# VectorE's steps interleaved in a convolution, layer norm and routed-expert kernel

### Which function is being tuned?

```python
x = x + _L0_xattn_ref(ctx_2048, ctx_2048, _layernorm(x), ssm_kernel, D, 8)
x = x + _L0_ffn_ref(_layernorm(x), router_w, Wa, Wb)
# _L0_xattn_ref, per head:
kv = jnp.einsum('bhil,bhjl->bijhl', k_, v_)                 # all pairs of 8 channels
y = jnp.fft.irfft(jnp.fft.rfft(kv, n=2*L) * jnp.fft.rfft(ssm_kernel, n=2*L), n=2*L)[..., :L]
out = jnp.einsum('bijhl,bhil->bjhl', y + kv * D[None, None, None, :, None], q_)
# _L0_ffn_ref, per row:
router_logits = x / norm @ router_w
rw, selected_experts = jax.lax.top_k(softmax(router_logits), 2)   # rw then sums to 1
out = out + combine[:, e, None] * (x @ Wa[e] @ Wb[e])       # over the 8 experts
```

### What does the change do?

`sum_pairs`, the choices, slots, arguments, shares, lengths, the table's steps and the lone own products become functions of one step each, and VectorE's loop puts one long operation, then at most a few short steps (`small(s, n)`), in turn. `products` and `q_sums` are each cut into their two instructions. TensorE's `ranks` moves from before unit 2 to behind unit 4 and unit 5 follows it. The start is reordered too: the taps and skips are one transfer on SyncE's queue, ScalarE's first moments and GpSimd's first scale cover heads in smaller groups, GpSimd does one power ahead of time, and expert weights are loaded over eight slots instead of four. From slot 19 ScalarE's second tail copy stands behind its first evacuation.

```diff
 
+            sp.dma_start(taps_mem[:, P:PAD + 1], taps).then_inc(s_taps, 16)
             load_x(0)
             sp.dma_start(cst[:, 0:K_UP], consts[:, 0:K_UP]).then_inc(s_first, 16)
             load_c_row(0)
             load_c(0)
+            sp.wait_ge(s_padd, 1)
+            sp.dma_start(padded, kp).then_inc(s_padw, 16)
             load_x(1)
+            sp.wait_ge(s_padw, 16)
+            load_toeplitz(0)
+            load_c_row(1)
             load_c(1)
-            load_c_row(1)
             sp.dma_start(wr[:], w_r.rearrange("(c p) e -> p c e", p=P)).then_inc(s_wr, 16)
             sp.dma_start(cst[:, K_UP:NK], consts[:, K_UP:NK]).then_inc(s_const, 16)
             load_x(2)
-            load_x(3)
-            sp.wait_ge(s_padw, 16)
             load_x_turned(0)
-            for h in range(4, 8):
+            for h in range(3, 8):
                 load_x(h)
...
-                n = s - 3
-                if 0 <= n < NB:
+                n, inner = divmod(s - 3, 2)
+                if 0 <= n < NB and inner == 0:
                     sp.dma_start(wa[:, :, n, :], w_a[:, n * P:(n + 1) * P, :].rearrange("e p n -> p e n")).then_inc(s_wa, 16)
+                elif 0 <= n < NB:
                     part = slice(2 * n, 2 * n + 2)
                     sp.dma_start(wb[:, part], w_b[part].rearrange("e p n -> p e n")).then_inc(s_wb, 16)
...
-            pool.wait_ge(s_set, 2)
+            nc.gpsimd.memset(rstd1[:, 0:1], 1.0).then_inc(s_set, 1)
+            pool.wait_ge(s_set, 3)
+            power(shift1[:, 0:1], rstd1[:, 0:1], s_set)
+            pool.wait_ge(s_set, 4)
             scale1(0, 1, 1)
-            scale1(1, 4, 2)
+            scale1(1, 2, 2)
...
-            act.dma_start(kp[:, P:PAD], taps).then_inc(s_taps, 16)
-            act.dma_start(skips[:], skip).then_inc(s_taps, 16)
-            act.wait_ge(s_padd, 1)
-            act.dma_start(padded, kp).then_inc(s_padw, 16)
             moments1(0, 0)
-            act.wait_ge(s_padw, 16)
-            act.dma_start(toep[:, 0, :], bass.AP(padded.tensor, 1, [[1, P], [1, L]])).then_inc(s_t[0], 16)
             norm_q(0)
             q_out(0)
-            for h in range(1, 4):
-                moments1(h, 1)
+            moments1(1, 1)
             norm_q(1)
+            for h in range(2, 4):
+                moments1(h, 2)
             for s in range(END):
-                if 1 <= s <= H:
+                if 1 <= s < opens(0):
                     copy_tails(s - 1, 1)
                 evacuate(s, 0)
                 evacuate_all(s, 0)
+                if opens(0) <= s <= H:
+                    copy_tails(s - 1, 1)
...
                 experts(s, 1)
                 through_all(s, 1)
-                if s % QUAD == 1 and 0 <= (s - 5) // QUAD < NSQ:
-                    ranks((s - 5) // QUAD)
                 if this:
                     convolve(s, 2)
...
                 if this:
                     convolve(s, 4)
+                routed = s % QUAD == 1 and 0 <= (s - 5) // QUAD < NSQ
+                if routed:
+                    ranks((s - 5) // QUAD)
+                    convolve(s, 5)
                 if back:
                     turn_x2(s - 1)
                     logits(s - 1)
                 experts(s, 3)
                 through_all(s, 3)
-                if this:
+                if this and not routed:
                     convolve(s, 5)
                 experts(s, 4)
...
-            def sum_pairs(h, i):
-
-                first = SUMS * (2 * h + i)
+            def sum_pairs(h, i, k):
+
+                done = SUMS * (2 * h + i) + k
                 w = wt[:, HALVES[i]]
                 own, rolled = spaced(w, TAIL, STRIP), spaced(w, TAIL - B, STRIP - B)
                 rest = w[:, :, W0:WREC].rearrange("p n (d c) -> p n d c", d=3)
-                dve.wait_ge(s_wt, NU * h + NU // 2 * (i + 1))
-                dve.wait_ge(s_tail, 2 * (2 * h + i + 1))
-                nc.vector.tensor_tensor(rolled, own, rolled, ALU.add).then_inc(s_sum, 1)
-                dve.wait_ge(s_sum, first + 1)
-                dve.wait_ge(s_xt, 16 * (h + 1))
-                nc.vector.tensor_tensor(rest, rest, rolled, ALU.add).then_inc(s_sum, 1)
-                dve.wait_ge(s_sum, first + 2)
-                nc.vector.tensor_tensor(w[:, :, W0:W4], w[:, :, W0:W4], w[:, :, W4:WX], ALU.add).then_inc(s_sum, 1)
-                dve.wait_ge(s_sum, first + 3)
-                if h and i == 0:
-                    dve.wait_ge(s_lg, h)
-                nc.vector.tensor_tensor(x2t[:, HALVES[i]], w[:, :, W0:W4], w[:, :, WX:WREC], ALU.add).then_inc(s_sum, 1)
-
...
             var_eps(0, 1, dev1, ve1, s_ve1)
-            products(0)
+            near_products(0)
+            far_products(0)
             own_products(0)
-            q_sums(0)
-            dve.wait_ge(s_dev1, 4)
-            var_eps(1, 4, dev1, ve1, s_ve1)
+            near_q_sums(0)
+            far_q_sums(0)
+            dve.wait_ge(s_dev1, 2)
+            var_eps(1, 2, dev1, ve1, s_ve1)
+            weigh(0, 0)
+            weigh(0, 1)
             dve.wait_ge(s_mean, 1)
             nc.vector.scalar_tensor_tensor(wr_c[:], m_ps[:, 0:E].unsqueeze(1).to_broadcast([P, NB, E]), -1.0 / L, wr[:], ALU.mult, ALU.add)\
                 .then_inc(s_wrc, 1)
+
+            def small(s, n):
+
+                q, turn = divmod(s - 4, QUAD)
+                if not 0 <= q < NQ:
+                    turn = None
+                win = window_of_head(QUAD * q) if turn is not None and q < NSQ else None
+                ended = win is not None and QUAD * q + QUAD - 1 == last_head(win)
+                picks = STEPS if q < NSQ else STEPS - 3
+                if s % 2 and 0 <= (s - 3) // 2 < H // 2 and 5 <= n < 8:
+                    lengths((s - 3) // 2, n - 5)
+                if ALONE <= s + 1 < H and 12 <= n < 18:
+                    own_products_alone(s + 1, n - 12)
+                if turn == 0 and n >= 12:
+                    choose(q, n - 12)
+                if turn == 1:
+                    if PLACES - 12 + n < picks:
+                        choose(q, PLACES - 12 + n)
+                    if n in (10, 11) and q < NSQ:
+                        slots(q, n - 10)
+                    if n == 11 and ended:
+                        keep_ends(win)
+                    if n in (13, 14):
+                        arguments(q, n - 13)
+                    if n >= 13 and ended:
+                        make_table(win, n - 13)
+                if turn == 2:
+                    if ended and PLACES - 13 + n < TAB - 1:
+                        make_table(win, PLACES - 13 + n)
+                    elif ended and PLACES - 13 + n < YTAB - 1:
+                        find_outputs(win, PLACES - 12 + n - TAB)
+                    if 12 <= n < 15:
+                        shares(q, n - 12)
+                if s == 0 and n == 14:
+                    dve.wait_ge(s_dev1, 4)
+                    var_eps(2, 4, dev1, ve1, s_ve1)
+                if n == PLACES - 1 and s >= 2 and s % 2 == 0 and s // 2 - 1 < H // 2:
+                    d = s // 2 - 1
+                    dve.wait_ge(s_dev2, 2 * d + 2)
+                    var_eps(2 * d, 2 * d + 2, dev2, ve2, s_ve2)
+                if n == PLACES - 1 and s in BATCHES:
+                    lo, hi = BATCHES[s]
+                    dve.wait_ge(s_dev1, hi)
+                    var_eps(lo, hi, dev1, ve1, s_ve1)
+
             for s in range(END):
-                this, following, quad = s < H, s + 1 < H, (s - 5) // QUAD
-                routed = s % QUAD == 1 and 0 <= quad < NQ
-                if this:
+                this, following, back = s < H, s + 1 < H, 1 <= s <= H
+                if 0 < s < H:
                     weigh(s, 0)
+                small(s, 0)
+                if 0 < s < H:
                     weigh(s, 1)
-                if 1 <= s <= H:
-                    sum_pairs(s - 1, 1)
+                small(s, 1)
+                if back:
+                    sum_pairs(s - 1, 1, 0)
+                small(s, 2)
                 if s + 1 < ALONE:
                     own_products(s + 1)
-                if s % 2 and 0 <= (s - 3) // 2 < H // 2:
-                    lengths((s - 3) // 2)
+                small(s, 3)
+                if back:
+                    sum_pairs(s - 1, 1, 1)
+                small(s, 4)
                 if this:
                     weigh(s, 2)
+                small(s, 5)
+                if back:
+                    sum_pairs(s - 1, 1, 2)
+                small(s, 6)
+                if this:
                     weigh(s, 3)
-                ended = window_of_head(QUAD * quad) if routed and quad < NSQ and QUAD * quad + QUAD - 1 == last_head(window_of_head(QUAD * quad)) else None
-                choosing = s % QUAD == 0 and 0 <= (s - 4) // QUAD < NQ
-                if routed and quad < NSQ:
-                    slots(quad)
-                if ended is not None:
-                    keep_ends(ended)
+                small(s, 7)
+                if back:
```

(236 more changed lines are left out.)

135 lines of the change are left out of this document (60 added, 75 removed).

### What does the profiler show before the change?

How to read it: one execution, slowest core, us unless ns; L and a number is a source line. 1 busy time by engine, 2 the same in 40 slices (tenths; PEclk the granted TensorE clock), 3 DMA queues, 4 the chain that set the end, 5 groups by cost and what they waited for, 6 DMA issues and landing times.

```text
span 709.8 us, 10972 instructions
## 1 busy us (share of the span) xinstructions
PE 640.9 (90%) x3260; PEld 481.7 (68%) x3260; DVE 540.5 (76%) x1078; ACT 337.6 (48%) x877; POOL 178.1 (25%) x184
## 2 busy tenths in 40 slices
PE   3988988888988898789999999999989999999994
PEld 2766766667767677567777778777767766775442
DVE  2799998999999999978888898889887433610147
ACT  4455443444534554255556566455534465564000
POOL 1000053017106303400160006000510077300660
PEclk9999999999999999899999999999999999999998
DMA  8347468226234523764465445444565389984783
GB/s 261 94 133 233 139 187 245 96 84 225 80 96 145 189 91 100 236 185 139 139 239 157 141 137 200 150 141 139 175 219 161 105 300 397 339 288 184 216 285 141
DMA packets 85736, 127.98 MB, mean 180 GB/s; under 512 B 8048, under 2 KB 40432, under 8 KB 85680
## 3 DMA queue, kind: packets, MB, share of 16 engines
q1 hardware_dynamic: 76432, 97.51, 43.2%
q0 software_dynamic: 8960, 29.37, 11.6%
q10 hardware_dynamic: 288, 0.41, 0.3%
HBM read 79.73 MB, written 47.53 MB: 179 GB/s over the span
## 4 chain that ended last, share of the span: by engine, by line
PE 60%; DVE 27%; DMA 6%; issue 5%; SPq 2%; ACT 1%; DVEq 0%; ACTq 0%
PE y L778 25%; PE h_ps L844 8%; PE o_ps L863 7%; DVE weighted L1087 4%; PE y L915 4%; PE y L888 4%; PE xg_ps L826 4%; DVE weighted L1084 4%; DVE pair L1046 2%; DVE qs L1053 2%; PE m_ps L802 2%; DVE weighted L1073 2%; DMA weighted<-in_x_turned_dram 2%; DVE weighted L1089 2%; DVE weighted L1070 2%
## 5 line engine op out<-in xcount | busy, mean ns | idle before, releaser
L778 PE MATMUL y<-pair,toep 128*128 128x320 f32 (+1 forms) x1280 | 345.0, 414 | 18.5 <-DVE weighted L1073 6.8
L778 PEld LDWEIGHTS y<-pair,toep 128*128 128x128 f32 x1280 | 234.1, 193 | 78.4 <-issue 15.8
L487 POOL TENSOR_TENSOR rstd<-ve,minus_half 128x2 f32<-128x2 f32 (+3 forms) x25 | 21.2, 848 | 369.1 <-DVE ve L1009 368.9
L844 PEld LDWEIGHTS h_ps<-wa,xg_turned 128*128 128x128 f32 x560 | 71.1, 193 | 35.3 <-issue 35.3
L1073 DVE TENSOR_TENSOR weighted<-y,qs 128x320 f32<-128x320 f32 x128 | 62.2, 486 | 27.4 <-PE y L778 25.3
L844 PE MATMUL h_ps<-wa,xg_turned 128*128 x560 | 77.1, 281 | 3.4 <-ACT hidden_turned L636 3.1
L512 POOL DMA_INDIRECT sorted_rows<-xn,slot_of x56 | 73.5, 1313 | 23.9 <-issue 14.9
L863 PE MATMUL o_ps<-wb,hidden_turned 128*128 x140 | 73.6, 608 | 0.8 <-ACT hidden_turned L636 0.8
L564 ACT COPY weighted<-weighted 128x288 f32<-128x288 f32 x64 | 28.3, 442 | 91.8 <-DVE weighted L1073 91.8
L1087 DVE TENSOR_TENSOR weighted<-weighted 128x768 f32<-128x768 f32 x64 | 61.3, 958 | 5.9 <-DMA weighted<-in_x_turned_dram 3.7
L1070 DVE TENSOR_TENSOR weighted<-y,qs 128x256 f32<-128x256 f32 x128 | 53.7, 419 | 12.2 <-PE y L778 11.4
(11 more groups left out here) (131 smaller groups left out, 876.5 us busy)
## 6 DMA issues: line engine op xcount, KB each, us to landing
xg<-sorted_rows SPq DMA_DIRECT2D x70, 256.0 KB, 3.6
outputs<-yo SPq DMA_DIRECT2D x70, 256.0 KB, 2.7
c_in<-in_c_t_dram SPq DMA_DIRECT2D x32, 352.0 KB, 4.9
x<-in_x_t_dram SPq DMA_DIRECT2D x32, 256.0 KB, 5.4
weighted<-in_x_turned_dram SPq DMA_DIRECT2D x32, 256.0 KB, 3.3
out_dram<-x SPq DMA_DIRECT2D x32, 256.0 KB, 2.9
toep<-padded_taps SPq DMA_DIRECT2D x31, 256.0 KB, 4.3
sorted_rows<-zeros SPq DMA_DIRECT2D x23, 256.0 KB, 3.9
```

Source lines behind the costliest of these rows:

```text
L778: product = pe.matmul(y_ps[no % YB][:, 0:hi - lo], toep[:, h % 2, (r - n) * P:(r - n + 1) * P], pair[:, h % 2, n, lo:hi], start=(n == 0), ...
L844: product = pe.matmul(h_ps[:, 0:RANK], xgt[:, n * P:(n + 1) * P], wa_flat[:, bass.ds(offsets[t] + n * RANK, RANK)], start=(n == 0), stop=( ...
```

### What were the times without the change?

| what | value |
|---|---|
| time, median of 3 (lowest, highest) | 710.43 us (710.16, 712.32) |
| the profiled execution: time, span | 711.64 us, 709.8 us |
| busy PE, DVE, ACT, POOL | 640.9, 540.5, 337.6, 178.1 us |
| PE `t_ps` (L763) waits for DVE `pair` (L1016), 60 to 320 us | 19.5 us in 16 waits |
| PE `y` (L778) waits for DVE `weighted` (L1073, L1070), 60 to 320 us | 6.0 and 5.9 us |
| start of the products (L1046) in slots 12 and 16 | 201.83 and 261.09 us |
| DVE `weighted` (L1087) waits for the DMA of x_turned | 3.7 us in all |
| PE busy 300 to 400, 400 to 500 us | 96.32, 98.70 us |

### What was predicted before the run?

VectorE was taken to set the pace between about 60 and 300 us, TensorE later. The terms, stage, start, transfer and first tile, summed as 710.4 - 23 - 4 - 2 + 3 = 684 us, range 675 to 696.

### Faster or slower?

The kernel now needs 5.0% less time.

The changed kernel takes 674.77 us (median of four runs, 672.33 to 676.75) against 710.29 us (also four runs): a ratio of 0.9499, 95% interval 0.9451 to 0.9547. The forecast was 684 us, with a range of 675 to 696. The profiled execution took 676.75 us, its span 675.0 us. The page after gives these busy times.

The account below looks back on a forecast made before the run.

Parts of the forecast that it names:

- The rival: Order theory, set for the follow-up runs: TensorE is handed its units sooner; at most 680 us with all waits.
- The stage that VectorE bounds: About 60 to 300 us: parting dependent neighbours cuts the slot from 14.8 to 13.4 to 13.6 us, 23 us over 18 heads.
- The start: Before the first unit is weighed: VectorE waits for two heads' deviations, not four, tap transfers leave ScalarE; about 4 us gained.
- The late x_turned transfer: Spreading the expert weight loads should save some 2 us of this transfer's lateness.
- The first expert tile: Routing table finished a slot later, so this tile may wait 2 to 3 us longer; 3 us charged.
- The late stage: After about 300 us: TensorE is at 96 to 98%, so a faster VectorE brings nothing.
- The strongest way to slower: Spread pair sums and tail copies behind ScalarE's evacuation delay TensorE, 13 heads by 2 us: 714 us; slower 0.03.

### Why the forecast named the cause and undersized the gain

The main cause of the measured outcome is that an independent neighbour starts on VectorE while the operation before it is still finishing. A 256-wide operation that took 0.46 us from start to start ahead of its dependent takes 0.34 us ahead of an independent one, and a step of a few elements 0.07 instead of 0.19 to 0.21 us. With the changed order kept and only the waits behind dependent steps put back, the kernel took 700.06 us instead of 674.77: 25.3 of the 35.5 us gained. With the waits behind long operations alone it took 685.16 us, behind the short steps alone 682.2 us. The rival, that TensorE merely gets its units in a better order, is refuted as the main cause by the run with all these waits, which kept the new order and lost most of the gain. With the dependent steps side by side again, but the early own products, the late ranks and the moved transfers kept and no wait added, the kernel took 704.21 us.

**The stage that VectorE bounds: right.** The forecast parted seven pairs of long operations a head and about 24 short steps in four heads at 0.12 us each, let TensorE limit the slot at 13.4 to 13.6 us, and came to 23 us over 18 heads. From head 1 to head 18 23.5 us were gained in 17 slots, 13.56 us a slot against 14.94. Over four heads the waits give 4.89 of 5.83 us back; what is missing to the 6.3 us of the sum (4 x 0.84 + 2.9) is most likely hidden by TensorE, which is busy 52.05 of 53.44 us. That the size fits so closely is partly luck: over the whole stage the waits give back 17.5 us, the new order and the moved transfers hold the other 6.0, and the waits for the x_turned transfer told below, which were not foreseen, stand against them.

**The start: about right.** Four us were forecast for fewer deviations to wait for and the tap transfers moved; 3.0 were gained up to the second head's products.

**The late x_turned transfer: wrong.** x_turned is the residual that the second pair step adds. Two us were to be saved by spreading the weight loads. By themselves they most likely do save it: with the pair sums in a row again and the weight loads spread, the waits for this transfer were 0.8 us in all, in the kernel before 3.7. But the interleaving costs more than that. The idle time ahead of the operation that adds x_turned rose from 5.9 to 11.2 us, 8.7 of it in four slots, every fourth one (up to 53.06, 108.31, 163.47 and 218.26 us), and TensorE waits 7.8 us in all behind them. The transfer starts when the last pair step of the head before is done and is needed at the second pair step of its own head. Between the two lay 6.7 us before (172.4 to 179.1 us) and lie 5.4 us after (155.1 to 160.5 us). In most slots that is enough (3.0 us from issue to landing at 198.7 us), but the transfer issued at 155.1 us took 8.3 us, and VectorE went on at 163.47 us; those issued at 99.9 and 211.6 us took 8.4 and 6.6 us. In the last three of these slots rows are being scattered to memory meanwhile, and in the second and third expert weights are loaded as well; which of them slows the transfer was not tried. The loss lies inside the 23.5 us.

**The first expert tile: the wait was right, the balance was not.** The forecast charged 3 us, because the spread table is finished a slot later. TensorE does wait longer for the first tile, 5.14 us against 2.86, which is 2.3 us longer, as foreseen (2 to 3). What the forecast left out is that the block of dependent table steps that used to keep TensorE from its next unit for 3.71 us has gone: the two slots together are 0.7 us shorter.

**The late stage: the step that failed.** "Later TensorE is at 96 to 98% and a faster VectorE brings nothing" put the whole stretch at zero. It gained 7.6 us: 1.9 us from head 20 to 29, 5.0 us from head 29 to 31 and 0.7 us to the end. The percentages were those of 300 to 500 us, and even there the idle rest held waits that could be ended; the largest gain lies mostly behind them, from 484 to 528 us, where TensorE was busy for 40.27 of 43.78 us, 92%. One wait of 2.69 us before head 30's first unit came of VectorE's blocks for the second table and the own products, and TensorE's granted clock from 520 to 525 us was 0.66 after it; with the blocks back in the changed kernel the wait was 2.81 us, the clock after it 0.66 again, and 4.2 of the 5.0 us were lost. Putting back only that slot's block cost a wait of 1.06 us, so the longer stall needs the rest of the long order too. The other part, about 0.95 us in every four heads, comes of the other engines' order: before, TensorE waited 0.82 us for ScalarE's copy of the turned hidden rows, and that copy stood behind two tail copies; after, it stands ahead of them and the wait is gone. The kernels with waits or blocks put back, which keep TensorE's and ScalarE's new order, keep that gain too (74.7 us for four heads against 75.7). The timelines point to the moved tail copy; it was not tried apart from the later ranks.

The forecast of 684 us was thus 9 us short: 7.6 us of the late stage taken as nothing, and 3.7 us at the first tile, where a loss of 3 was charged and 0.7 were gained, less 1 us at the start and about 1.5 us in the stage that VectorE bounds, transfer included. The strongest way to slower, that the spread pair sums and the moved tail copies delay TensorE where it is the bound, did not happen: from 300 to 500 us TensorE has no idle time. Its sum was off as well, since 13 heads by 2 us on top of 684 make 710 us and not 714.

Two places can be held against these runs. The Trainium skill, "Vector Engine (DVE) Microarchitecture Reference", section "Measured stream behaviour on trn2", gives 1.0417 ns a column plus about 75 ns an instruction after overlap, measured on streams of 32-bit integers. By these figures of the Trainium skill 256 columns are an estimated 0.34 us, and the trace, in f32, agrees with 0.33 to 0.34 us between independent starts. The Trainium skill, "VectorE: DVE Perf Modes", section "The DRAIN you can't avoid", reports eight copies at 13.88 us with a semaphore after each and the same with one after the last alone, and says that the semaphore costs nothing extra there; it also says that a next operation that is not held starts earlier. Here waits on the operation just before cost 25.3 us in an unchanged order; the measurement decides.

### What carries over to other kernels?

Read the start-to-start distance of neighbours on an engine, not their durations: if an operation gives way sooner to an independent neighbour than to its dependent, placing one independent operation between every two dependent ones is worth up to that difference each time, and the steps of a short chain can be scattered singly between long operations. Count the gain only until the next engine is full, and look for transfers whose room shrinks with the slot (here from 6.7 to 5.4 us). And where that other engine is at 96 to 98%, look up each of its remaining waits before writing that the rest cannot gain: a wait of 2.69 us, with a fallen clock behind it, stood in two heads that came out 5.0 us shorter.

### What did the runs show of the hardware that was not expected?

A stall of TensorE can cost more than its own length, because the granted clock may fall behind it, and the length of the stall alone does not tell whether it falls. After idle times of 2.69, 2.77 and 2.81 us in three kernels the mean of the next microseconds (520 to 525, 165 to 170 and 510 to 515 us) was 0.66, and around the wait of 5.14 us, from 280 to 285 us, it was 0.50, the lower of the two levels (1.2 of 2.4 GHz). Yet after 2.86 us of idle time, at 109.82 us in the changed kernel, it stayed at 1.00 from 110 to 115 us, as it did after the wait of 1.06 us in the kernel with one slot's block put back.

The clearest pair is one wait in two executions: 1.62 us at 528.54 us in the changed kernel, 1.63 us at 527.99 us in that same kernel with one slot's block put back, both for VectorE's x_turned. These are the windows behind it, in that order.

```profile
528.00:533.00 5.00, 4.46 (x29) 3.50 (x30) 2.68 (x15) 3.28 (x9) 0.74 (x2) 1.00 0.27 95
...
527.50:532.50 5.00, 4.51 (x21) 3.38 (x22) 2.70 (x14) 2.46 (x7) 0.80 (x2) 0.68 0.19 52
```

From head 31 to the end the first execution takes 180.9 us, the second 183.1. The same wait, of 1.60 to 1.77 us, was followed by a clock of 1.00 in both kernels with one kind of waits put back (179.9 and 181.1 us to the end), and of 0.66 and 0.74 in those with all waits and with the steps side by side (183.6 and 183.0 us). So the fall goes with about 2.6 us here, as the mean of the three against that of the other three, and differences of that size between single executions need not come of what was changed. What decides whether the clock falls these runs do not show.
